# Context split ahead of the root of x's variance on GpSimd, and the readout added to x a whole row at a time

**Profile.** One profiled execution on the slowest core, in us unless ns is written; L12 is line 12 of the kernel. 1 busy time (PEld: TensorE's weight loads), 2 busy tenths in 40 slices (PEclk: granted clock), 3 DMA queues, 4 the chain that ended last, 5 costly groups with the idle time before them and its releaser, 6 DMA issues.

```text
span 588.5 us, 10858 instructions
## 1 busy us (share of the span) xinstructions
PE 459.7 (78%) x3576; PEld 368.3 (63%) x3576; DVE 488.4 (83%) x1087; ACT 372.4 (63%) x687; POOL 401.2 (68%) x525
## 2 busy tenths in 40 slices
PE   1999898989898898989898989898865774676400
PEld 1988687868686877878787868686853542222100
DVE  3339689898988989898989898988997588999990
ACT  1468396968687787768696968687664668223200
POOL 2124859787787878787879787787846530667784
PEclk9999799999999999999999999999995866768755
DMA  7741261725343453616181625333000000000083
GB/s 289 265 179 37 97 227 55 269 106 217 145 179 144 180 193 131 259 63 251 78 318 58 266 108 216 145 144 143 2 2 0 1 2 0 5 4 6 6 310 126
DMA packets 19386, 76.87 MB, mean 131 GB/s; under 512 B 6064, under 2 KB 7040, under 8 KB 17280
## 3 DMA queue, kind: packets, MB, share of 16 engines
q1 hardware_dynamic: 17376, 75.73, 33.8%
q0 software_dynamic: 1664, 0.43, 0.4%
q10 hardware_dynamic: 288, 0.00, 0.0%
HBM read 42.17 MB, written 33.98 MB: 129 GB/s over the span
## 4 chain that ended last, share of the span: by engine, by line
POOL 32%; DVE 27%; PE 21%; issue 15%; ACT 3%; DMA 1%; POOLq 1%; DVEq 0%; ACTq 0%
DVE ST L1384 7%; POOL CTXL L574 6%; POOL RR L592 5%; DVE X L1334 5%; POOL out_dram L702 4%; PE PS L987 4%; PE PS L1038 4%; POOL VAR L587 3%; DVE XH L1553 3%; POOL CTXH L572 3%; PE PS L1040 3%; PE PS L1039 3%; POOL WV L589 3%; PE PS L974 3%; DVE CAND L1417 2%
## 5 line engine op out<-in xcount | busy, mean ns | idle before, releaser
L974 PE MATMUL PS<-CT,XT 128*128 128x128 f32 x1024 | 136.5, 279 | 2.1 <-ACT XT L739 2.0
L739 ACT ACTIVATE SG<-PS,GB 128x512 f16<-128x512 f32 x128 | 98.6, 776 | 53.8 <-PE PS L987 52.7
L974 PEld LDWEIGHTS PS<-CT,XT 128*128 128x128 f32 x1024 | 123.9, 191 | 8.6 <-ACT XT L739 4.8
L1334 DVE SCALAR_TENSOR_TENSOR X<-PS,COEF,X 128x512 f32<-128x512 f32 x128 | 92.1, 738 | 37.8 <-PE PS L1040 34.2
L987 PE MATMUL PS<-IDENT,XH 128*128 128x128 f32 x512 | 80.4, 282 | 22.4 <-issue 17.3
L1365 DVE COPY_PREDICATED XH<-KBITS,XH 128x1024 f32<-128x1024 int32 (+2 forms) x192 | 88.9, 534 | 3.3 <-DVE XH L1365 0.2
L987 PEld LDWEIGHTS PS<-IDENT,XH 128*128 128x128 f32 x512 | 62.4, 144 | 42.1 <-issue 28.7
L803 ACT ACTIVATE JUNK<-X 128x1024 bf16<-128x1024 f32 x64 | 67.3, 1051 | 30.1 <-DVE X L1334 30.1
L1384 DVE BATCH_NORM_STATS2 ST<-X 128x6 f32<-128x512 f32 x128 | 81.7, 682 | 4.0 <-DMA X<-in_x_dram 4.0
L702 POOL DMA_INDIRECT out_dram<-XH,IDX x52 | 61.5, 1182 | 32.8 <-DVE XH L1563 18.2
L739 ACT ACTIVATE XT<-PS 128x512 f32<-128x512 f32 x128 | 74.2, 600 | 15.1 <-PE PS L953 13.4
(11 more groups left out here) (166 smaller groups left out, 910.0 us busy)
## 6 DMA issues: line engine op xcount, KB each, us to landing
X<-in_x_dram SPq DMA_DIRECT2D x16, 2048.0 KB, 8.1
out_dram<-X SPq DMA_DIRECT2D x64, 512.0 KB, 2.9
CTX<-in_ctx_dram SPq DMA_DIRECT2D x16, 512.0 KB, 5.6
out_dram<-XH,IDX POOLq DMA_INDIRECT x52, 2.1
SLOPE<-L_ffn_spline_slopes_dram SPq DMA_DIRECT2D x1, 64.0 KB, 4.7
XN<-_L_ffn_spline_bases_dram SPq DMA_DIRECT2D x1, 64.0 KB, 2.2
XN<-L_ffn_spline_slopes_dram SPq DMA_DIRECT2D x1, 64.0 KB, 2.2
G<-in_g_xattn_dram ACTq DMA_DIRECT2D x1, 0.5 KB, 2.8
```

What stands on the lines that cost most here:

```text
L739: nc.scalar.activation(out, source, function, **more).then_inc(bank_free, 1)
L974: mm = nc.tensor.matmul(keys[:, i, :], XT[:, c % 4, i * P:(i + 1) * P], CT[:, c, :], start=False, stop=(c == NC - 1 and i == R - 1))
L1334: nc.vector.scalar_tensor_tensor(X[:, k, i, cols], OB[n % 2], COEF[:, i:i + 1], X[:, k, i, cols], ALU.mult, ALU.add, accum_out=OSUM[:, i, ...
```

**Timings so far.**

- median of 3 runs: 592.5 us (589.5 to 594.13)
- profiled execution: 590.35 us, span 588.5 us
- TensorE busy: 459.7 us (78%)
- VectorE busy: 488.4 us (83%)
- ScalarE busy: 372.4 us (63%)
- GpSimd busy: 401.2 us (68%)
- VectorE's additions of the readout (line 1334): 128 of them, 92.1 us, 738 ns each
- GpSimd's low part of the context (line 574): 16 of them, 38.4 us, 2397 ns each
- chain that ended last: GpSimd 32%, VectorE 27%, TensorE 21%, issue 15% of the span

**Reference program.**

```python
x = x + jnp.tanh(g_xattn[0]) * _L0_xattn_ref(_layernorm(x, axis=-1), ctx_2048, mask_BxS2_bk0)
x = x + jnp.tanh(g_ffn[0]) * _L0_ffn_ref(_layernorm(x, axis=-1), ...)   # x: (16, 512, 1024) float32

def _L0_xattn_ref(hidden_states, memory_tokens, memory_mask):
    scores = jnp.einsum('bsd,bmd->bsm', hidden_states, memory_tokens) * scale
    scores = jnp.where(memory_mask[:, None, :], scores, neg_inf)
    attn = jax.nn.softmax(scores, axis=-1)
    readout = jnp.einsum('bsm,bmd->bsd', attn, memory_tokens)
    ...
def _forward(x, ln_gamma, ln_beta, spline_bases, spline_slopes, output_scale):
    mu = jnp.mean(x, axis=-1, keepdims=True)
    var = jnp.mean(jnp.square(x - mu), axis=-1, keepdims=True)
    xn = (x - mu) * jax.lax.rsqrt(var + LN_EPS) * ln_gamma + ln_beta
    # signs of xn choose one of 64 slices of 16 columns for each token;
    # a spline with the slice's own range over all tokens replaces that slice
    ...
```

**Patch.** On GpSimd the split of the context comes ahead of the root of x's variance. The readout of a row is computed into both banks before VectorE adds it, in one instruction over 1,024 columns whose sum is that of the row, so that GpSimd no longer adds two sums; the counts of the semaphores go by rows. TensorE's and ScalarE's order in the second half of a step follows: per row one readout, two column blocks of normalized rows, and one block of context or x. At the last batch the readout takes two pairs of banks in turn, the coefficient is made ahead of the normalized rows, and VectorE normalizes one row more.

```diff
-        ORDER = [..., (2, "h0"), (2, "h1"), (2, "h2"),
-                 (2, "h3"), (-1, "ctx0"), (2, "h4"), (2, "h5"), (-1, "ctx1"), (2, "h6"),
-                 (-1, "x0"), (2, "h7"), (-1, "x1")]
+        ORDER = [..., (2, "h0"), (2, "h1"),
+                 (-1, "ctx0"), (2, "h2"), (2, "h3"), (-1, "ctx1"), (2, "h4"), (2, "h5"), (-1, "x0"),
+                 (2, "h6"), (2, "h7"), (-1, "x1")]
+        def readout_banks(st, i):
+            first = 3 if last_at(st, 1) and i % 2 else 5
+            return PS[:, first:first + 2, :]
 # GpSimd, x1_statistics
-                    wait_apart(pool, x1_half, 2 * R * (b + 1), p_apart)
-                    chain.link(nc.gpsimd.tensor_tensor(SM[:, :], OSUM[:, :, 0], OSUM[:, :, 1], ALU.add))
+                    wait_apart(pool, x1_row, R * (b + 1), p_apart)
 # GpSimd, first_rows
-                    for i in range(R - 2):
+                    for i in range(R - 3 if last_at(st, 2) else R - 2):
 # GpSimd, step
                 x1_statistics(st)
+                if last_at(st, 1):
+                    coefficient(st)
                 first_rows(st)
-                coefficient(st)
+                if not last_at(st, 1):
+                    coefficient(st)
 ...
+                split_context(st)
                 x_rstd(st)
-                split_context(st)
 # ScalarE, step
-                for c in range(NC):
-                    take_h(st, c)
+                for i in range(R):
+                    take_h(st, 2 * i)
+                    take_h(st, 2 * i + 1)
 ...
+                    if i < 2 and st.on(-1):
+                        take(st, f"ctx{i}", CT[:, 4 * i:4 * i + 4, :].rearrange("p c k -> p (c k)"))
+                    if i >= 2:
+                        take_x(st, i - 2, -1)
+                    if i < R - 1 and not last_at(st, 1):
+                        square(st, i, 1)
 # TensorE
+            def readout(st, i):
+                if st.on(1):
+                    b = st.batch(1)
+                    if i == 0:
+                        pe.wait_ge(pt_low, b + 1)
+                        pe.wait_ge(ctx_low, b + 1)
+                    if not last_at(st, 1) or i == 0:
+                        if i > 0 or st.after(1, 1):
+                            pe.wait_ge(x1_row, R * b + i)
+                    elif i > 1:
+                        pe.wait_ge(x1_row, R * b + i - 1)
+                    rows, k, banks = slice(i * P, (i + 1) * P), b % 2, readout_banks(st, i)
+                    for h in range(2):
+                        cols = slice(h * HALF, (h + 1) * HALF)
+                        nc.tensor.matmul(banks[:, h, :], PTH[:, rows], CTXH[:, k, cols], start=True, stop=False)
+                        nc.tensor.matmul(banks[:, h, :], PTH[:, rows], CTXL[:, k, cols], start=False, stop=False)
+                        mm = nc.tensor.matmul(banks[:, h, :], PTL[:, rows], CTXH[:, k, cols], start=False, stop=True)
+                    mm.then_inc(o_full, 1)
 # TensorE, step
+                for i in range(R):
                     if not last_at(st, 1):
+                        readout(st, i)
+                    turn_h(st, 2 * i)
+                    if i > 0:
+                        key(st, 2 * i - 1)
+                    turn_h(st, 2 * i + 1)
+                    if i < 2:
+                        turn_context(st, i)
+                    else:
+                        turn_x(st, i - 2, -1)
+                    key(st, 2 * i)
 # VectorE, last_row
+                    if last_at(st, 2):
+                        nc.vector.tensor_scalar(normed_rows(st, 2)[:, R - 3, :], X[:, st.row_slot(2), R - 3, :],
+                                                RR[:, 1, R - 3:R - 2], NMR[:, R - 3:R - 2], ALU.mult,
+                                                ALU.add).then_inc(normed, 1)
 # VectorE, add_readout
-                    nc.vector.scalar_tensor_tensor(X[:, k, i, cols], OB[n % 2], COEF[:, i:i + 1],
-                                                   X[:, k, i, cols], ALU.mult, ALU.add,
-                                                   accum_out=OSUM[:, i, h:h + 1]).then_inc(x1_half, 1)
+                    nc.vector.scalar_tensor_tensor(X[:, k, i, :], readout_banks(st, i).rearrange("p n d -> p (n d)"),
+                                                   COEF[:, i:i + 1], X[:, k, i, :], ALU.mult,
+                                                   ALU.add, accum_out=SM[:, i:i + 1]).then_inc(x1_row, 1)
 # VectorE, step
                 add_readout(st, 0)
+                x_stats(st, 1)
                 add_readout(st, 1)
-                x_stats(st, 1)
+                x_stats(st, 2)
                 add_readout(st, 2)
+                x_stats(st, 3)
                 add_readout(st, 3)
-                x_stats(st, 2)
-                add_readout(st, 4)
-                add_readout(st, 5)
-                x_stats(st, 3)
-                add_readout(st, 6)
-                add_readout(st, 7)
```

**Estimate beforehand.** The prediction took a 27.58 us batch, four compute engines nearly full, its chain of waits closing through GpSimd. Some 14 batches at 1.3 us each give 18 us, nothing for the end: 574 us, range 563 to 587.

**Outcome.** The edit saved 5.4% of the run time.

The kernel after takes 561.22 us (median of four runs, 558.06 to 567.11), the kernel before 592.06 us beside it: 31 us less, where 18 us were forecast, and just below the range of 563 to 587 us. The ratio is 0.9463, with a 95% interval of 0.939 to 0.9536; it leaves out the longest run, 567.11 us, which is the profiled one.

A forecast was written before the change was run, and what follows sets the result against it.

The forecast's parts named there:

- GpSimd's wait: On GpSimd before WL: the split fills the 2.67 us idle, so SQM moves by 1.2 to 1.5 us a batch.
- VectorE's NBIAS: On VectorE: NBIAS took 1.89 us, ended with CTXL, and should shrink by over 1 us without the split there.
- 1.3 us each: Gain counted for each batch, from SQM on GpSimd moving by 1.2 to 1.5 us, with VectorE able to follow.
- Some 14 batches: Number of batches over which the gain of 1.3 us each was counted, giving 18 us.
- nothing for the end: At the end of the kernel: no gain was counted.
- The additions by rows: On VectorE: fused additions of the readout, 0.73 us a half before, save some tenths of a us more.
- The way to slower: TensorE, both banks in one row, waits 0.7 us for each of three rows; kernel near 600 us; slower over 1%: 0.05.

**Why the prediction was right in kind and too small.**

**The main cause is the exchange of two lines on GpSimd.** With the context's split put ahead of the root of x's variance, and nothing else, the kernel before fell from 590.8 to 560.1 us; with all the rest of the change and the split left behind the root it took 591.4 us. No gain of the row-wise readout can be measured.

**GpSimd's wait: right.** The prediction said that GpSimd's idle 2.67 us ahead of WL, the first step to the root of x's variance, would be filled by the split; and that SQM, the first step that takes ScalarE's squares on the way to x1's variance, would then wait for the fourth row's square and move by 1.2 to 1.5 us a batch. Counted from the end of NMR, the last of x1's factors, in the round before, SQM started after 20.56 us (277.94 less 257.38) and starts after 19.32 us (289.58 less 270.26): 1.24 us. The square stayed where it was, within about 0.1 us of the same count (19.0 and 19.1 us).

**VectorE's NBIAS: right.** The prediction expected this instruction for the softmax to lose over 1 us. Its four elements a partition took 1.89 us and ended at 277.03, as CTXL, the low part of the split on GpSimd, ended at 277.01; after, with no split beside it, they take 0.17 us. The Trainium skill, page "SBUF — State Buffer", section "Who interferes with whom", says that a VectorE instruction with two SBUF inputs contends with a GpSimd instruction that reads SBUF, that the shared pair of ports is an exclusive lock, and that the order of issue decides who blocks. By that rule NBIAS, which started 0.52 us behind CTXL, had to wait for CTXL's end, and the trace agrees: 1.89 us beside CTXL, 0.17 us without it.

**"1.3 us each" was the term that failed.** The sum took SQM's move as the whole gain of a round, 1.3 us. A round fell from 27.52 to 25.73 us, 1.79 us. The missing half microsecond lies behind SQM, where the sum took GpSimd's chain to the factors as fixed: 6.96 us before (277.94 to 284.90), 6.41 us after (289.58 to 295.99). VAR, the variance, went from 1.33 to 1.02 us, the first WV behind it from 1.03 to 0.46 us, NMR from 0.47 to 0.19 us; against that SQM grew from 0.22 to 0.57 us and MR from 0.23 to 0.43 us. Before, VAR ran from 278.34 to 279.67 while VectorE's first wide copy under a mask ran from 278.32 to 279.63, and WV ended within 0.1 us of the second. The kernel before, with the end of the factors of the round ahead:

```profile
256.91 0.47 POOL L597 TENSOR_SCALAR NMR<-MR 128x4 f32<-128x4 f32 x1 [0.19 <-POOL YA L596]
...
278.32 1.31 DVE L1365 COPY_PREDICATED XH<-KBITS,XH 128x1024 f32<-128x1024 int32 x1
278.34 1.33 POOL L587 TENSOR_TENSOR VAR<-SQM,MSQ 128x4 f32<-128x4 f32 x1 [0.18 <-POOL SQM L586]
...
279.86 1.03 POOL L589 TENSOR_SCALAR WV<-VAR 128x4 f32<-128x4 f32 x1 [0.20 <-POOL VAR L587]
...
284.43 0.47 POOL L597 TENSOR_SCALAR NMR<-MR 128x4 f32<-128x4 f32 x1 [0.19 <-POOL YA L596]
```

With NBIAS short and GpSimd waiting for the square, part of these copies is over before GpSimd's small instructions come. That this shortens the chain is read from the rows and was not tried alone. It fits that VAR and the first WV took 0.20 and 0.23 us where, with the split first and VectorE held back by two more reductions, they came ahead of the copies.

**"Some 14 batches", and nothing for the end, were too few.** With the split alone, where every steady round ran at full clock, 3.4 us came up to the first factors, 25.0 us in the next 13 rounds and 3.5 us in the last two; 1.6 us were lost behind them. The sum's 18 us thus missed some 7 us in the rounds and 5.3 us outside them. The 3.4 us are the split's too: CTXL ran at 41.45, in the idle time ahead of the first WL, and not at 53.76 behind it. The first of the 13 rounds alone gave 4.0 us (29.9 to 25.9 us, from start to start of the factors); before, it ran at a mean granted clock of 0.88. Some 2 us of the gain are owed to that round, and nothing in the prediction stands for them.

**The additions by rows: no gain.** The prediction counted on some tenths of a microsecond a batch from them. VectorE spends 81.9 us on them in place of 92.1 us, and the steady round with the split left behind the root was 27.45 us all the same: VectorE then waited 0.73 us for GpSimd's factors. At the last batch, one pair of banks made the last two rounds 48.0 us long, against 41.6 us with readout by halves and the split first; a second pair and the other parts there bring 38.0 us. The whole kernel with the rows and all this (561.2 us) is not apart from the one without (560.1 us).

**The way to slower did not come about.** The prediction feared that TensorE would stand idle while a whole row is added, 0.7 us ahead of each of three rows. It waits for an addition once a round, 1.14 us ahead of the second row (0.88 us before); ahead of the third and fourth row it has three blocks of transposes to do, and no such wait shows.

**Two paths, one cause.** In the kernel before, VectorE had done its work for the round at 284.86 and GpSimd the factors at 284.90. The split held up both, GpSimd's directly and VectorE's through NBIAS. With the split first and 1.4 us a batch put back on VectorE, a steady round at full clock took 27.6 us in place of 25.8 us: VectorE had no room either. (The kernel took 605.9 us, more than this explains: eight of 13 rounds then ran at a mean granted clock of 0.94 or 0.89, and the last two rounds took 8.4 us more.) How much of the gain each path alone would have given wasn't tried apart from this.

**What to carry to other kernels.**

If an engine idles for one input while it holds work whose inputs are there, put that work first, and look at what it held up on the other engines too. A tiny instruction that takes microseconds and ends with a long one of another engine names what holds it. Where two paths meet within 0.1 us, a change that shortens one of them can be worth nothing: with additions by rows alone VectorE was done early, waited 0.73 us for GpSimd, and the round stayed at 27.45 us.

**What the runs showed of the hardware that was not expected.**

VectorE's masked copies and GpSimd's small instructions held each other up, and which of them was held depended on which had started first. With the split first and the reduction to MX made three times, GpSimd's power RR (1.67 us) started just ahead of the copies, which took 7.29 us in place of 5.64 us, and MR and YA behind it were stretched in turn. In the next round MR, four elements a partition, took 2.88 us, and in the kernel after, in the round of 26.8 us, VAR took 3.14 us in place of 1.02 us:

```profile
287.14 2.88 POOL L595 TENSOR_TENSOR MR<-RR,MEAN 128x4 f32<-128x4 f32 x1 [0.18 <-POOL RR L592]
```

```profile
316.05 3.14 POOL L591 TENSOR_TENSOR VAR<-SQM,MSQ 128x4 f32<-128x4 f32 x1 [0.18 <-POOL SQM L590]
```

TensorE's clock, which was in no term of the sum, shows in both kernels, and most of all with the split first and VectorE held back, where steady rounds took 27.6 us at 1.00, 29.0 to 29.2 us at a mean of 0.94 and 30.5 to 31.3 us at 0.89. Windows of two rounds after, then of one before (us, busy us of each engine, granted clock, share of DMA, GB/s):

```profile
167.46:193.15 25.69, 24.14 (x217) 21.57 (x215) 22.79 (x48) 20.99 (x42) 21.43 (x29) 1.00 0.48 185
...
322.80:350.19 27.39, 25.06 (x205) 21.77 (x204) 22.93 (x48) 20.45 (x40) 21.53 (x29) 0.94 0.45 174
```

```profile
62.50:91.90 29.40, 27.00 (x203) 22.50 (x204) 22.02 (x49) 21.22 (x41) 20.78 (x27) 0.88 0.43 162
```

At 1.00 the clock is at the upper of its two levels, 2.4 GHz (the lower is 1.2 GHz), and the round after takes 25.7 us; at a mean of 0.94 it takes 1.7 us more. The round ahead of that fall (295.99 to 322.80) was at 1.00, with TensorE busy for 25.24 of 26.81 us; it is the one in which VAR took 3.14 us, and was 1.1 us longer though at full clock. Before, a round at 0.88 took 29.4 us in place of 27.5 us.
